# First attention of an 8-core transformer megakernel: scores through the product of the query and key weights

## The chip, the cores and the metric

The kernel runs on the 8 cores of one Trainium2 chip. Each core computes one sequence of the batch of eight and talks to no other core. The metric is the device time in microseconds (us) of the slowest core.

## The reference, cut to what matters

Four blocks follow each other, each as `x = x + layernorm(block(layernorm(x)))`: an attention with a small convolution on its values, a feed-forward block with ternary weights, a retention-like attention, and a block of mixtures of experts. One sequence has T = 2048 tokens and D = 1024 features. The change concerns the first block:

```python
qkv = x @ W_qkv + b_qkv                      # x is the layernormed input here
q, k, v = jnp.split(qkv, 3, axis=-1)
scores = jnp.einsum('bid,bjd->bij', q, k) * (1.0 / np.sqrt(d))
scores = jnp.where(mask, scores, -jnp.inf)   # causal
A = jax.nn.softmax(scores, axis=-1)
C = w0 * v_prev + w1 * v + w2 * v_next       # v one token back, here, one token ahead
out = jnp.einsum('bij,bjc->bic', A, C) - diagA[:, :, None] * (w2 * v_next)
```

The second block needs the mean of |W1| and |W2| (4096 x 1024 each) before its weights can be made ternary. These sums are taken during the first block.

## The kernel before, in words

The program is written by hand for five engines, each with its own list of instructions, which wait for each other through semaphores. Within an engine everything runs in the order of the list, so a waiting instruction holds up all that stands behind it.

**Opening.** SyncE loads x in eight pieces of 1 MB (256 tokens each). VectorE takes the statistics of each tile of 128 tokens (L1008, L1021), GpSimd turns them into a scale and a shift (L1725 to L1727), ScalarE applies them (`n_apply`, L1438), TensorE transposes the tile (`n_transposes`, L419), and VectorE copies the transpose out of PSUM into `n1_fm`, in which features lie on partitions (L1025). A group of four tiles is called tg.

**Projections.** `qkv_group(n, tg)` (L430) multiplies 128 columns of `W_qkv` with the 512 tokens of one tg: 8 matmuls of 512 columns into one of three PSUM buffers, which ScalarE empties (`qkv_evict`, L1449 values, L1452 keys, L1455 queries). n runs over 24 blocks of columns, in the order 2 value, 2 key, 2 query blocks. Blocks 0 to 3 are taken tg by tg with the opening; blocks 4 to 23 follow with all four tg each. The weights come in 12 pieces of 256 columns through a double buffer, by GpSimd's queue with a cast to bf16.

**Convolution.** For each of the eight blocks fc of value features VectorE makes `cfm` and `dfm`, each 128 x 2048, from `v_sb` (four instructions, L1032 to L1036). There is one buffer of each. TensorE transposes them in four blocks of eight transposes (`conv_transposes(fc, q)`, L442), and VectorE copies each block out (L1043) into `C_tm` and `D_tm`. `cfm` for the next fc is made only when all four blocks of this fc are transposed. The table `conv_at = {4: 0, 6: 1, 8: 2, 11: 3, 14: 4, 17: 5, 20: 6, 23: 7}` says beside which n the transposes of which fc stand.

**Sums of |W|.** 64 pieces of 512 KB are loaded by SyncE, and ScalarE sums each (`abs_sum`, L1432): one after every second group of blocks 4 to 23 (NQ = 40 in all), the rest in the attention loop (`abs_tiles`): one in each of its first four iterations, then two.

**Attention loop** (`it` from 0 to 16). TensorE makes the scores of 128 queries against all keys up to them (L491, from `q_fm` and `k_fm`), ScalarE takes the exponential (L1517), TensorE transposes the probabilities (L480), ScalarE copies them out (`PT1`, L1492), and TensorE multiplies them with `C_tm` (L517). VectorE adds the diagonal term and the first residual (L1111, L1130) on `xin`, four buffers of x that GpSimd loads again from the moment at which the last projection group is done. The loop hands over to the feed-forward block: ScalarE waits for the last x1 (`s_x1m`) ahead of its first gelu (L1551).

Of the kernel before, what the change touches and what calls it, by code (L numbers as in the profile page):

```python
# [12 lines left out]
T = 2048  # L13
# [59 lines left out]
def build():  # L73
# [24 lines left out]
    bqs = sb("bqs", [128, 8], F32)  # L98
    npii = sb("npii", [128, 16], F32)
# [170 lines left out]
    with ExitStack() as z:  # L270
# [6 lines left out]
                                          sem("q_bias_scaled"), sem("vconv_loaded"))  # L277
    s_x = [sem("x_loaded%d" % k) for k in range(4)]
    s_u = [sem("p1_loaded%d" % k) for k in range(NSLOT1)]
    s_abs = sem("abs_summed")  # L280
    s_t = [sem("p2_loaded%d" % k) for k in range(NSLOT)]
# [4 lines left out]
    s_w = [sem("wqkv_loaded%d" % k) for k in range(2)]  # L286
# [38 lines left out]
    s_x3r = [sem("x3_loaded%d" % k) for k in range(4)]  # L325
# [9 lines left out]
    def chunk(n):  # L335

        m = n // 2
        return m % 3, m // 3 * 2 + n % 2

    def qkv_count(n, tg):  # L340

        return 4 * tg + n if n < 4 else 4 * n + tg

    def v_count(fc):
        return qkv_count(fc // 2 * 6 + fc % 2, 3) + 1

    conv_at = {4: 0, 6: 1, 8: 2, 11: 3, 14: 4, 17: 5, 20: 6, 23: 7}
# [62 lines left out]
    def tensor_program(t):  # L410
# [3 lines left out]
        def n_transposes(i):  # L414
# [3 lines left out]
            for c in range(ND):  # L418
                ins = t.transpose(ps_tr[i % 2][:, c * 128:(c + 1) * 128], n0t[i % 2][:, c * 128:(c + 1) * 128], idbf[:])  # L419
            ins.then_inc(s_tr, 1)  # L420

        def qkv_group(n, tg):
            m, k = n // 2, qkv_count(n, tg)
            o = (m % 2) * 2048 + (n % 2) * 128
            if n % 2 == 0 and tg == 0:
                t.wait_ge(s_w[m % 2], 16 * (m // 2 + 1))
            if k >= 3:
                t.wait_ge(s_qev, k - 2)
            for kc in range(ND):
                ins = t.matmul(ps_qkv[k % 3][:], wbuf[:, o + kc * 256:o + kc * 256 + 128],  # L430
# [3 lines left out]
        def conv_transposes(fc, q):  # L434
            c = 4 * fc + q
            if q == 0:
                t.wait_ge(s_cb, fc + 1)
            if c >= 2:
                t.wait_ge(s_cev, c - 1)
            src = cfm if q < 2 else dfm  # L440
            for j in range(8):
                ins = t.transpose(ps_ct[c % 2][:, j * 128:(j + 1) * 128],  # L442
                                  src[:, (q % 2) * 1024 + j * 128:(q % 2) * 1024 + (j + 1) * 128], idbf[:])
            ins.then_inc(s_ct, 1)

# [1589 lines left out]
```

## Time and profile before

| | before |
|---|---|
| median of 3 runs | 2450.31 us (2450.04 to 2453.55) |
| profiled execution, its own time | 2448.34 us |
| its span on the slowest core (core 5) | 2446.6 us |
| spans of the 8 cores | 2431.9 to 2446.6 us |
| TensorE matmul busy | 2117.4 us (87%) |
| VectorE, ScalarE, GpSimd busy | 1136.1, 747.9, 308.7 us |
| first transposes of x; first projection group | 13.84, 36.62 us |
| first scores | 259.33 us |

The span runs from the first to the last instruction of the core. The profiled execution is 2 us shorter than the median. Each stage has its own limit, so the shares of the whole span say little about one stage.

### The profile page before, as it was taken

The page shows a single profiled execution, that of the slowest core. Times are in us where ns is not written, and L with a number is a line of the kernel's source. Part 1 is how long each engine was busy: PE and PEld are TensorE (multiplying, and loading weights), DVE is VectorE, ACT ScalarE, POOL GpSimd, SP SyncE. Part 2 cuts the span into 40 slices and gives each one's busy share as a digit, 9 for nine tenths or more (in the row PEclk, how much of TensorE's full clock was granted, in tenths as well). Part 3 has the DMA queues.
Part 4 walks back from the last instruction along what each step waited for, and adds up shares of the span by engine and source line. Part 5 has one row for each costly group of instructions (what it writes and reads, how often), then busy time and mean ns, then how long its engine had stood idle before and what let it go on. Part 6 is the DMA issues. An engine that isn't in the chain of part 4 may idle for free.

```text
span 2446.6 us, 34159 instructions; the slowest of 8 cores (2431.9 to 2446.6 us)
## 1 busy us (share of the span) xinstructions
PE 2117.4 (87%) x11840; PEld 1057.9 (43%) x11840; DVE 1136.1 (46%) x1872; ACT 747.9 (31%) x1111; POOL 308.7 (13%) x672
## 2 busy tenths in 40 slices
PE   3799798999999975567677667999999999999996
PEld 1355354444444432344344344444444444444442
DVE  3444676666666656564664566222212221122245
ACT  2366564433333221322311476311111111111122
POOL 2300332100000044221220111000000000000023
PEclk9899999999999996698898899999999999999998
DMA  6367763522222193300000600311213121111024
GB/s 172 45 173 173 232 207 128 131 70 75 77 73 70 44 126 71 62 36 1 35 30 7 104 1 1 69 35 35 46 24 70 25 45 35 35 35 35 35 94 147
DMA packets 98597, 177.92 MB, mean 73 GB/s; under 512 B 31728, under 2 KB 46080, under 8 KB 98432
## 3 DMA queue, kind: packets, MB, share of 16 engines
q0 software_dynamic: 64512, 66.68, 15.8%
q1 hardware_dynamic: 33920, 109.06, 14.0%
q8 instruction: 100, 1.64, 0.3%
q14 instruction: 65, 0.53, 0.1%
HBM read 199.88 MB, written 25.17 MB: 92 GB/s over the span
## 4 chain that ended last, share of the span: by engine, by line
PE 74%; DVE 10%; issue 6%; ACT 4%; DMA 3%; POOL 3%; DVEq 0%; POOLq 0%; ACTq 0%; SPq 0%
PE ps_m L988 16%; PE ps_i5a L909 9%; PE ps_h L595 9%; PE ps_i5b L909 9%; PE ps_y L625 8%; PE ps_qkv L430 7%; PE ps_pj L650 6%; DVE bst L1008 4%; PE ps_o L517 2%; PE ps_s L491 2%; PE ps_om L893 1%; ACT n1b L1592 1%; PE ps_w L554 1%; ACT q_fm L1677 1%; DMA bq_pp<-L_attn_b_qkv 1%
## 5 line engine op out<-in xcount | busy, mean ns | idle before, releaser
L1415 DVE SCALAR_TENSOR_TENSOR X<-ps_m,rw_tm,X 128x512 f32<-128x512 f32 x256 | 190.9, 750 | 651.2 <-PE ps_m L988 651.2
L988 PE MATMUL ps_m<-w2b,hm 128*128 128x512 bf16 x2048 | 447.5, 379 | 1.9 <-DVE X L1415 1.9
L988 PEld LDWEIGHTS ps_m<-w2b,hm 128*128 128x128 bf16 x2048 | 200.0, 98 | 244.3 <-issue 3.2
L625 PE MATMUL ps_y<-w2c,hf 128*128 128x512 bf16 x1024 | 232.6, 385 | 22.4 <-DVE X L1186 22.4
L909 PE MATMUL ps_i5a<-q_fm,w1b 128*128 128x512 bf16 x1024 | 235.6, 384 | 7.6 <-ACT hm L1645 7.6
L595 PE MATMUL ps_h<-q_fm,w1c 128*128 128x512 bf16 x1024 | 236.8, 383 | 1.4 <-ACT w1c L1526 1.4
L909 PE MATMUL ps_i5b<-q_fm,w1b 128*128 128x512 bf16 x1024 | 231.4, 379 | 2.0 <-ACT hm L1645 2.0
L1645 ACT ACTIVATE hm<-ps_i5a 128x1024 bf16<-128x1024 f32 x64 | 65.5, 1023 | 535.3 <-PE ps_i5a L909 535.3
L1186 DVE TENSOR_TENSOR X<-X,ps_y 128x512 f32<-128x512 f32 x224 | 152.5, 687 | 127.5 <-PE ps_y L625 127.3
L650 PE MATMUL ps_pj<-wqkv,n1b 128*128 128x384 bf16 x1024 | 189.9, 339 | 17.3 <-DVE acc L1219 15.6
L430 PE MATMUL ps_qkv<-n_fm,wbuf 128*128 128x512 bf16 x768 | 181.6, 394 | 17.9 <-DVE n_fm L1025 10.1
L1551 ACT ACTIVATE hf<-ps_h,b_pp 128x512 bf16<-128x512 f32 x128 | 88.0, 688 | 323.3 <-PE ps_h L595 323.2
L625 PEld LDWEIGHTS ps_y<-w2c,hf 128*128 128x128 bf16 x1024 | 99.3, 99 | 142.2 <-issue 32.7
L909 PEld LDWEIGHTS ps_i5a<-q_fm,w1b 128*128 128x128 bf16 x1024 | 101.1, 99 | 131.5 <-issue 14.0
L909 PEld LDWEIGHTS ps_i5b<-q_fm,w1b 128*128 128x128 bf16 x1024 | 100.1, 98 | 122.5 <-issue 2.5
L595 PEld LDWEIGHTS ps_h<-q_fm,w1c 128*128 128x128 bf16 x1024 | 99.6, 99 | 115.8 <-issue 6.5
L650 PEld LDWEIGHTS ps_pj<-wqkv,n1b 128*128 128x128 bf16 x1024 | 99.5, 101 | 84.9 <-issue 32.1
L430 PEld LDWEIGHTS ps_qkv<-n_fm,wbuf 128*128 128x128 bf16 x768 | 75.5, 101 | 107.8 <-issue 31.3
L1645 ACT ACTIVATE hm<-ps_i5b 128x1024 bf16<-128x1024 f32 x64 | 65.5, 1024 | 146.5 <-PE ps_i5b L909 146.5
L1008 DVE BATCH_NORM_STATS2 bst<-X 128x6 f32<-128x512 f32 x160 | 102.0, 679 | 5.6 <-DVE X L1186 1.7
L1104 DVE SCALAR_TENSOR_TENSOR wtb<-tw,taus,thr 128x1024 bf16<-128x1024 f32 x64 | 82.2, 1284 | 11.3 <-DVE thr L1101 11.1
L1219 DVE SCALAR_TENSOR_TENSOR acc<-ps_pj,rw_tm,acc 128x384 f32<-128x384 f32 x96 | 59.3, 618 | 60.4 <-PE ps_pj L650 58.9
(304 smaller groups left out, 2250.6 us busy)
## 6 DMA issues: line engine op xcount, KB each, us to landing
wabs<-L_ffn_W SPq DMA_DIRECT2D x64, 512.0 KB, 4.5
tw<-L_ffn_W SPq DMA_DIRECT2D x64, 512.0 KB, 4.0
w1b<-L_ffn_w POOLq DMA_DIRECT2D x8, 2048.0 KB, 13.9
w2b<-L_ffn_w POOLq DMA_DIRECT2D x8, 2048.0 KB, 13.5
xs<-L_attn_x SPq DMA_DIRECT2D x8, 1024.0 KB, 8.8
xin<-L_attn_x POOLq DMA_DIRECT2D x16, 512.0 KB, 6.3
x_sc<-xin POOLq DMA_DIRECT2D x16, 512.0 KB, 5.7
xr<-x_sc SPq DMA_DIRECT2D x16, 512.0 KB, 3.5
```

Of the source, the lines that this page charges most:

```text
L430: ins = t.matmul(ps_qkv[k % 3][:], wbuf[:, o + kc * 256:o + kc * 256 + 128], n1_fm[:, kc * T + tg * 512:kc * T + (tg + 1) * 512], start=(k ...
L595: ins = t.matmul(ps_h[ic][:], w1c[c % 2][:, dc * 512 + ic * 128:dc * 512 + (ic + 1) * 128], act_fm[:, dc * T + g_ * 512:dc * T + (g_ + 1) ...
L625: ins = t.matmul(ps_y[k % 3][:], hf[n % 2][:, ic * 512 + u * 128:ic * 512 + (u + 1) * 128], w2c[c % 2][:, ic * 1024 + half * 512:ic * 1024 ...
L650: ins = t.matmul(ps_pj[k % 2][:], n1b[p // 4 % 2][:, cc * 512 + (p % 4) * 128:cc * 512 + (p % 4 + 1) * 128], wqkv[:, e * 3072 + cc * 384:e ...
L909: ins = t.matmul(ps_i5[ipr % 2][:, half * 512:(half + 1) * 512], w1b[:, o + cc * 1024 + ic * 128:o + cc * 1024 + (ic + 1) * 128], act_fm[: ...
L988: ins = t.matmul(ps_m5[k % 4][:], hm[n % 2][:, ic * 512 + u * 128:ic * 512 + (u + 1) * 128], w2b[:, o + ic * 1024 + half * 512:o + ic * 10 ...
L1008: ins = v.bn_stats(bst[:, 12 * u + 6 * half:12 * u + 6 * half + 6], src[:, half * 512:(half + 1) * 512])
L1104: v.scalar_tensor_tensor(wtb[j % 2][:], twa, taus[:, 2 * m:2 * m + 1], thr[:], ALU.is_gt, ALU.add).then_inc(s_wt, 1)
L1186: v.tensor_add(dd, dd, ps_y[k % 3][:]).then_inc(s_yadd, 1)
L1415: v.scalar_tensor_tensor(dd, ps_m5[k % 4][:], rw2_tm[:, i * 8 + e:i * 8 + e + 1], dd, ALU.mult, ALU.add).then_inc(s_mev, 1)
L1551: s.activation(hf[n % 2][:, ic * 512:(ic + 1) * 512], ps_h[ic][:], AF.Gelu, bias=b1_pp[:, c * 4 + ic:c * 4 + ic + 1]).then_inc(s_hev, 1)
L1645: s.activation(hm[n % 2][:, ipr * 1024:(ipr + 1) * 1024], ps_i5[ipr % 2][:], AF.Gelu).then_inc(s_mg, 1)
```

## The change

The score of query i against key j is (n_i Wq + bq)(n_j Wk + bk)', up to the scale. The terms that hold bk are the same for all j in a row, and softmax drops them. What is left is n_j · (M' n_i + Wk bq), with M = Wq Wk'. The changed kernel computes M once (1024 x 1024), then the queries n M, and the scores against `n1_fm` itself. Keys are no longer projected.

- **Values first.** `v_group(fc, tg)` projects all eight value blocks for each tg. The transposes of the next four x tiles stand between its groups (one after fc 1, 3, 5, 7), `n_apply` of a tile on ScalarE after the eviction of fc 0, 2, 4, 6. Value weights come in three pieces (256, 256 and 512 columns), with no double buffer.
- **Weight transposes.** Wk and Wq are loaded as they lie (four pieces of 2 MB read), and their 16 blocks are transposed on TensorE (`qk_weight_transposes(c)`, 8 transposes each): 12 during the last value groups, with VectorE copying out, 4 in the product, with ScalarE copying out.
- **Product.** `qk_product(a)`: 16 groups of 8 matmuls of 512 columns. `qk_bias` makes Wk bq with 64 matmuls of 2 columns. Here also the convolution transposes of fc 0 stand.
- **Queries.** `q_group(fc, tg)`: 32 groups, with `conv_transposes(fc + 1, tg)` behind each of the first 28.
- **q/k/v bias** is loaded as 24 contiguous rows and transposed by one matmul, where a load of 3072 single elements stood. GpSimd no longer waits for it.
- **Sums of |W|**: NQ = 36, four buffers instead of two. One sum stands after the four last pairs of product groups and after every query group. The first load waits for the last value group. The loads of sums 36 and 37 wait for the last query group, and all of `abs_tiles` are two per iteration.
- **Memory**: the attention's `P1`, `PT1`, `o_sb` and `xin` move to the place where the keys were. ScalarE's waits for the last x1 ahead of the first gelu, and for stored x1 ahead of the second feed-forward group, are gone; VectorE waits for stored x1 in the second group.

```diff
@@ tensor_program
+        for tg in range(4):
             t.wait_ge(s_trev, 4 * tg + 4)
-            for n in range(4):
-                qkv_group(n, tg)
-        for n in range(4, 24):
+            for fc in range(ND):
+                v_group(fc, tg)
+                if tg < 3 and fc % 2 == 1:
+                    n_transposes(4 * tg + 4 + fc // 2)
+                if tg == 2 and fc >= 4:
+                    qk_weight_transposes(fc - 4)
+                if tg == 3:
+                    qk_weight_transposes(4 + fc)
+        for a in range(ND):
+            qk_product(a)
+            if a == 0:
+                qk_bias()
+            if a < 4:
+                qk_weight_transposes(12 + a)
+            if a in (4, 5):
+                conv_transposes(0, 2 * (a - 4))
+                conv_transposes(0, 2 * (a - 4) + 1)
+        for fc in range(ND):
             for tg in range(4):
-                qkv_group(n, tg)
-                if n in conv_at:
-                    conv_transposes(conv_at[n], tg)
+                q_group(fc, tg)
+                if fc < 7:
+                    conv_transposes(fc + 1, tg)
@@ vector_program
+        for j in range(NT):
+            n1_copy(j)
+            if j + 4 < NT:
+                x_stats(j + 4)
+            if j == 13:
+                weight_evict(0)
+            if j == 14:
+                weight_evict(1)
+                weight_evict(2)
+        for c in range(3, 12):
+            weight_evict(c)
@@ scalar_program
+        for tg in range(4):
+            for fc in range(ND):
+                v_evict(fc, tg)
+                if tg < 3 and fc % 2 == 0:
+                    n_apply(4 * tg + 4 + fc // 2)
+        for fc in range(ND):
             for tg in range(4):
-                qkv_evict(n, tg)
-                if tg % 2 == 1:
-                    abs_sum(2 * (n - 4) + tg // 2)
+                q_evict(fc, tg)
+                abs_sum(4 + 4 * fc + tg)
@@ gpsimd_program
-            if i == 1:
-                g.wait_ge(s_bql, 16)
-                g.tensor_scalar(bqs[:], bq_pp[:, 0:8], 1.0 / 32.0, 0.0, ALU.mult, ALU.add).then_inc(s_bq, 1)
+            if i in (3, 4, 5, 6):
+                qk_weights(i - 3)
-        g.wait_ge(s_qp, 96)
+        g.wait_ge(s_qp, 80)
+        g.wait_ge(s_abs, NQ)
         for i in range(4):
             xin_load(i)
@@ sync_program
+            if k == 0:
+                q.wait_ge(s_qp, 32)
+            if k == NQ:
+                q.wait_ge(s_qp, 80)
+            if p >= 0:
+                q.wait_ge(s_abs, p + 1)
```

**TensorE, between two blocks of convolution transposes, before** (`ps_ct` with `cfm` or `dfm` are the transposes, `ps_qkv` the projections, x8 is one group):

```order
L442 MATMUL ps_ct<-idbf,cfm 128x128 x8
L430 MATMUL ps_qkv<-n_fm,wbuf 128x512 x8
L442 MATMUL ps_ct<-idbf,cfm 128x128 x8
L430 MATMUL ps_qkv<-n_fm,wbuf 128x512 x8
L442 MATMUL ps_ct<-idbf,dfm 128x128 x8
L430 MATMUL ps_qkv<-n_fm,wbuf 128x512 x8
L442 MATMUL ps_ct<-idbf,dfm 128x128 x8
L430 MATMUL ps_qkv<-n_fm,wbuf 128x512 x72
L442 MATMUL ps_ct<-idbf,cfm 128x128 x8
```

**The same place now**, with the waits (`conv_made` is the signal that VectorE has made `cfm` and `dfm`):

```order
L498 MATMUL ps_ct<-idbf,dfm 128x128 [waits conv_evicted]
L498 MATMUL ps_ct<-idbf,dfm 128x128 x7
L484 MATMUL ps_qkv<-n_fm,mqk_69 128x512 [waits qkv_evicted]
L484 MATMUL ps_qkv<-n_fm,mqk_69 128x512 x3
L484 MATMUL ps_qkv<-n_fm,mqk_70 128x512 x4
L498 MATMUL ps_ct<-idbf,cfm 128x128 [waits conv_made,conv_evicted]
L498 MATMUL ps_ct<-idbf,cfm 128x128 x7
```

Between the last block of `dfm` transposes of one fc and the first block of `cfm` transposes of the next stood 9 groups (at other fc 5); now one group stands there.

**TensorE, opening, now** (`ps_tr` are the transposes of x, `wv_b` the value weights):

```order
L504 MATMUL ps_k<-idf,bqr 128x24
L426 MATMUL ps_tr<-idbf,n0t_58 128x128 x8
L426 MATMUL ps_tr<-idbf,n0t_59 128x128 x8
L426 MATMUL ps_tr<-idbf,n0t_60 128x128 x8
L426 MATMUL ps_tr<-idbf,n0t_61 128x128 x8
L436 MATMUL ps_qkv<-n_fm,wv_b 128x512 x16
L426 MATMUL ps_tr<-idbf,n0t_58 128x128 x8
L436 MATMUL ps_qkv<-n_fm,wv_b 128x512 x16
```

Before, four transposes of x and four groups followed each other; now one transpose block follows every two groups, and a tg has eight groups.

## Rows read from the trace of the kernel before

**Rows 1.** The page: the chain that ended last, by line.

```profile
PE ps_m L988 16%; PE ps_i5a L909 9%; PE ps_h L595 9%; PE ps_i5b L909 9%; PE ps_y L625 8%; PE ps_qkv L430 7%; PE ps_pj L650 6%; DVE bst L1008 4%; PE ps_o L517 2%; PE ps_s L491 2%; PE ps_om L893 1%; ACT n1b L1592 1%; PE ps_w L554 1%; ACT q_fm L1677 1%; DMA bq_pp<-L_attn_b_qkv 1%
```

**Rows 2.** Timeline of TensorE, opening: start, us, engine, line, operation, idle before.

```profile
36.62 8.97 PE L430 MATMUL ps_qkv<-n_fm,wbuf 128*128 128x512 bf16 x32 [1.73 <-DVE n_fm L1025]
...
100.95 3.57 PE L430 MATMUL ps_qkv<-n_fm,wbuf 128*128 128x512 bf16 x8 [7.78 <-DMA wbuf<-L_attn_W_qkv]
```

**Rows 3.** Timeline of all engines, opening.

```profile
29.22 0.20 POOL L1731 TENSOR_SCALAR bqs<-bq_pp 128x8 f32<-128x8 f32 x1 [16.72 <-DMA bq_pp<-L_attn_b_qkv]
...
32.39 1.24 ACT L1438 ACTIVATE n0t<-xs,nmH,rsH 128x1024 bf16<-128x1024 f32 x1 [0.17 <-POOL nmH L1727]
```

**Rows 4.** DMA queues from 4 to 20 us, and landing times of x and of the weights.

```profile
q1 hardware_dynamic: 1040, 4.00, 84.6%
q0 software_dynamic: 793, 0.41, 20.5%
...
DMA to landing us min/median/max: 18.2/18.2/18.2
...
wbuf<-L_attn_W_qkv POOLq DMA_DIRECT2D x1, 512.0 KB, 22.2
```

**Rows 5.** Timeline of TensorE, projections with convolution transposes, and the first scores.

```profile
137.43 0.61 PE L442 MATMUL ps_ct<-idbf,cfm 128*128 128x128 bf16 x8
137.88 1.89 PE L430 MATMUL ps_qkv<-n_fm,wbuf 128*128 128x512 bf16 x8
...
143.95 0.61 PE L442 MATMUL ps_ct<-idbf,dfm 128*128 128x128 bf16 x8
...
257.77 0.61 PE L442 MATMUL ps_ct<-idbf,dfm 128*128 128x128 bf16 x8
259.33 0.61 PE L491 MATMUL ps_s<-k_fm,q_fm 128*128 128x128 bf16 x8 [0.94 <-DVE D_tm L1043]
```

**Rows 6.** Timelines of VectorE and TensorE around one making of cfm.

```profile
112.67 0.21 DVE L1049 TENSOR_TENSOR simsq<-sim_b 128x64 f32<-128x64 bf16 x1
...
114.97 0.75 DVE L1032 TENSOR_SCALAR cfm<-v_sb,wv_pp 128x2048 bf16<-128x2048 bf16 x1
...
121.56 0.61 PE L442 MATMUL ps_ct<-idbf,cfm 128*128 128x128 bf16 x8 [0.97 <-DVE cfm L1036]
...
144.67 0.69 DVE L1043 COPY D_tm<-ps_ct 128x1024 bf16<-128x1024 bf16 x1 [1.48 <-PE ps_ct L442]
145.28 0.15 DVE L1059 TENSOR_SCALAR nrm<-ps_k 1x16 f32<-1x16 f32 x1
```

**Rows 7.** Busy time by stretch: PE, PEld, DVE, ACT, POOL, then granted clock, DMA share, GB/s.

```profile
160.00:180.00 20.00, 20.00 (x119) 10.20 (x118) 7.62 (x8) 13.09 (x23) 0.87 (x1) 1.00 0.65 181
...
284.00:286.00 2.00, 0.00 (x0) 0.00 (x0) 1.85 (x4) 1.24 (x1) 1.58 (x5) 1.00 0.36 135
286.00:288.00 2.00, 1.86 (x11) 1.20 (x12) 1.36 (x4) 1.49 (x3) 1.54 (x4) 0.57 0.92 268
```

**Rows 8.** Timeline of TensorE, attention loop after an idle gap.

```profile
286.14 0.92 PE L508 MATMUL ps_n<-idbf,n2t 128*128 128x128 bf16 x8 [4.04 <-ACT n2t L1498]
286.85 3.29 PE L517 MATMUL ps_o<-C_tm,PT 128*128 128x512 bf16 x8
289.98 0.44 PE L480 MATMUL ps_at<-idbf,P 128*128 128x128 bf16 x5
```

**Rows 9.** Timeline of ScalarE, start of the attention loop.

```profile
261.88 0.26 ACT L1492 ACTIVATE PT<-ps_at 128x128 bf16<-128x128 bf16 x1
...
271.10 1.06 ACT L1432 ACTIVATE wabs<-wabs 128x1024 f32<-128x1024 f32 x1 [7.60 <-DMA wabs<-L_ffn_W]
```

**Rows 10.** Timeline of ScalarE, end of the attention loop.

```profile
435.20 1.28 ACT L1551 ACT_TABLE_LOAD   x1 [3.59 <-DVE xin L1130]
```

**Rows 11.** Groups: ScalarE's |W| sums, 84 to 259 us; the page's weight loads of L430.

```profile
L1432 ACT ACTIVATE wabs<-wabs 128x1024 f32<-128x1024 f32 x40 | 42.0, 1049 | 6.4 <-DMA wabs<-L_ffn_W 6.3
...
L430 PEld LDWEIGHTS ps_qkv<-n_fm,wbuf 128*128 128x128 bf16 x768 | 75.5, 101 | 107.8 <-issue 31.3
```

More of the change, by code:

```diff
@@ L285, in build @@
         sem(n) for n in ("x_stats", "x_rstd", "ln_applied", "ln_transposed", "ln_evicted")]
-    s_w = [sem("wqkv_loaded%d" % k) for k in range(2)]
+    s_w = [sem("wv_loaded%d" % k) for k in range(3)]
+    s_wn = [sem("wqk_loaded%d" % k) for k in range(4)]
+    s_wqe = sem("wq_late_evicted")
     s_qp, s_qev = sem("qkv_psum"), sem("qkv_evicted")
@@ L429, in qkv_group, with qk_weight_transposes @@
             for kc in range(ND):
-                ins = t.matmul(ps_qkv[k % 3][:], wbuf[:, o + kc * 256:o + kc * 256 + 128],
+                ins = t.matmul(ps_qkv[k % 3][:], wv_b[:, kc * 1024 + fc * 128:kc * 1024 + (fc + 1) * 128],
+                               n1_fm[:, kc * T + tg * 512:kc * T + (tg + 1) * 512], start=(kc == 0), stop=(kc == ND - 1))
+            ins.then_inc(s_qp, 1)
+        def qk_weight_transposes(c):
+            if c % 4 == 0:
+                t.wait_ge(s_wn[c // 4], 16)
+            if c in (12, 13):
+                t.wait_ge(s_cev, 12)
+            elif c > 13:
+                t.wait_ge(s_wqe, c - 13)
+            elif c >= 2:
+                t.wait_ge(s_cev, c - 1)
+            for j in range(8):
+                ins = t.transpose(ps_ct[c % 2][:, j * 128:(j + 1) * 128],
+                                  wnat[c // 4][:, (c % 4) * 1024 + j * 128:(c % 4) * 1024 + (j + 1) * 128], idbf[:])
+            ins.then_inc(s_ct, 1)
@@ new lines, in qk_product @@
+        def qk_product(a):
+            if a == 0:
+                t.wait_ge(s_cev, 8)
+            if a < 4:
+                t.wait_ge(s_cev, 9 + a)
+            else:
+                t.wait_ge(s_wqe, a - 3)
+            for half in range(2):
+                k = 32 + 2 * a + half
+                t.wait_ge(s_qev, k - 2)
+                for cc in range(ND):
+                    ins = t.matmul(ps_qkv[k % 3][:], wqT[a // 4][:, (a % 4) * 1024 + cc * 128:(a % 4) * 1024 + (cc + 1) * 128],
+                                   wkT[:, cc * 1024 + half * 512:cc * 1024 + (half + 1) * 512],
+                                   start=(cc == 0), stop=(cc == ND - 1))
+                ins.then_inc(s_qp, 1)
@@ new lines, in qk_bias, with q_group @@
+        def qk_bias():
+            t.wait_ge(s_bq, 1)
+            for b in range(ND):
+                for cc in range(ND):
+                    ins = t.matmul(ps_k[:, 96 + 2 * b:98 + 2 * b], wkT[:, cc * 1024 + b * 128:cc * 1024 + (b + 1) * 128],
+                                   bqhl[:, 2 * cc:2 * cc + 2], start=(cc == 0), stop=(cc == ND - 1))
+            ins.then_inc(s_bt, 1)
+        def q_group(fc, tg):
+            k = 48 + 4 * fc + tg
+            t.wait_ge(s_qev, 48 if k == 48 else k - 2)
+            for kc in range(ND):
+                m, o = mrow(kc)
+                ins = t.matmul(ps_qkv[k % 3][:], m[:, o + fc * 128:o + (fc + 1) * 128],
@@ L491, in scores @@
                     t.matmul(ps_s[:, w0:w1], q_fm[:, kc * T + i * 128:kc * T + (i + 1) * 128],
-                             k_fm[:, kc * T + w0:kc * T + w1], start=(kc == 0), stop=(kc == ND - 1 and not last))
+                             n1_fm[:, kc * T + w0:kc * T + w1], start=(kc == 0), stop=(kc == ND - 1 and not last))
             t.matmul(ps_s[:, W - 128:W], idbf[:], mneg[:], start=False, stop=True).then_inc(s_sps, 1)
@@ L1172, in vector_program @@
                 ternary(9 + 2 * n)
+            if n == 1:
+                for k in range(3):
+                    v.wait_ge(s_xst[k], 64)
             if n == 31:
@@ L1459, in scalar_program @@
+        for i in range(4):
             n_apply(i)
```

289 lines of the change are left out of this document (155 added, 134 removed).

## The prediction

> **What bounds the kernel now.** I read the chain that ended last first [rows 1]. It is TensorE nearly all the way, and only the projection part of it, L430 with 7% of the span, is touched. What the reader is to see next is where TensorE waits in that part. In the opening it waits for the bias: GpSimd sits 16.72 us behind a load of 3072 single elements [rows 3], so the first group starts at 36.62, and the first matmuls run at half pace [rows 2]. A second hole of 7.78 us, for weights, stands ahead of 100.95 [rows 2]. From there to the end at 257.77 TensorE is full: 20.00 us busy in 20, clock 1.00 [rows 5, 7]. The unit of this stretch is one group (8 matmuls) with one block of 8 transposes: from 137.43 to 143.95 there are three, so 2.17 us each, of which 0.45 are the transposes and 1.73 the group [rows 5]. The third thing to see is the making of `cfm`. VectorE starts it at 114.97 and TensorE's transposes start at 121.56: 6.59 us [rows 6]. Before that stand the last transposes (143.95), VectorE's copy 0.72 us later (144.67) and 0.61 until the next instruction (145.28) [rows 5, 6]. So from the last transposes of one fc to the first of the next lie 7.92 us at least. Before, nine or five groups cover it.
>
> All sums are made on the profiled execution (2448.3 us, span 2446.6) and moved to the median, 2450.3. About 0.2% (5 us) is what a measurement can tell from no change.
>
> **TensorE's work.** 768 matmuls of 512 columns become 640: 16 groups fewer, 27.7 us. 16 blocks of weight transposes come in, 7.1 us. The 64 matmuls of 2 columns have no row; each loads its own 128x128 weights. A transpose does that too in 0.055 us, a weight load alone takes 0.101 [rows 11]: 3.5 to 6.5 us, and I take 3.5, since transposes are the nearer row. Work falls by 17 us. The time depends on the waits.
>
> **Opening and values.** The small bias row load takes the bias off the path. x tiles 0 to 3 are ready as before, but the copy of tile 3 stands behind the statistics of tile 6, which needs the fourth x load, landing 18.2 us after its issue at about 3.4 [rows 4]: with statistics and copy, 25 us. The first weights landed 22.2 us after 2.76 [rows 4]; they are issued 2 us sooner now, beside one more x load. First group at 26.0.
> - 32 groups 55.3, 12 blocks of x transposes and 12 of weight transposes 10.7: 66.0 us.
> - Each x transpose after an odd fc waits for `n_apply`, which stands behind an eviction: 0.3 + 0.6 + 1.24 + 0.2 us against one group of 1.73, 0.6 us missing. Ten such, 6.0 us.
> - At the start of tg 1, 2, 3 the last tile has to be copied first, 1.2 us each, less the cover of one block: 3.2 us.
> - Start at half clock: 32 matmuls took 8.97 where 4 x 1.73 + 0.17 would do [rows 2]: 1.9 us.
> - The third weight piece is needed at about 36. By 27 us the queues have moved 6 MB of x and value pieces one and two follow; 2 MB more bring its landing to about 38.5: 2.4 us.
>
> Sum 79.5, so the product starts at 105.5.
>
> **Product.** Up to the last transposes of fc 0: 12 groups 20.8, biases 3.5, seven blocks 3.1: 27.4 us. VectorE then copies (0.97 after two blocks in a row, 0.61), makes what it made from 112.67 to 114.97 (2.3) and the query bias (0.8), and then `cfm` (6.59) [rows 6]: the first transposes of fc 1 start 38.6 us after the product's start, at 144.1. TensorE would be there 1 us sooner, so nothing else counts.
>
> **Queries.** Here lies the term that decides. Behind the last transposes of each fc stands one group, then the wait for `cfm`. The pace is VectorE's: 7.92 us, then three units, 6.52: 14.4 us for each fc, of which TensorE idles 5.75. That comes six times (fc 2 to 7): 86.6 us, where the work alone is 52. Then the clock. After an idle gap of 4.04 us it fell (0.57 from 286 to 288) [rows 7, 8], and from 286.14 to 289.98 ran what takes 2.17 us: 1.7 us lost; the start lost 1.9. Six gaps, 1.85 each: 11.1 us. The rest: 6.5 for fc 1, 1.6 because the last `cfm` waits for ScalarE's `kpow`, small matmuls 0.6, and the last block and four groups 7.4. Sum 113.8; the end comes at 257.9, against 257.77 + 0.45 = 258.2 [rows 5]. So the whole gain of the opening (the bias, the weights) and of 17 us less work is paid back in six waits: -0.3 us.
>
> ScalarE has an eviction (0.69) and a sum (1.05 + 0.19 [rows 11]) in each unit, 1.9 of 2.17 us, with a pause of 6 us per fc: hidden. 512 KB per sum at four per 16 us is half of what the queues moved: hidden.
>
> **Attention start.** Before, the first probabilities were copied out at 261.88, and then ScalarE waited until 271.10 for a piece of |W| that landed behind the four `xin` loads [rows 9]. Now pieces 36 and 37 are issued only at the end of the queries and both stand ahead of the first copy. 36 has 2 us of lead over `xin`, 37 lands with it: first copy some 5 us later. But the wait at 271 (12.9 after the end) was the one that counted, and 38 and 39 reach that point at about +15. Four more sums are 5 us of ScalarE. Bounds: nothing, and 6 us. I take 2, as VectorE's chain of 7.5 us per tile sets the pace soon after.
>
> **End of the loop.** ScalarE waited 3.59 us for the last x1 before the gelu table [rows 10]; the h matmuls end 0.9 us before that. Gain 0.9. VectorE's new wait for stored x1 comes 15 us after the stores: nothing; were they late, the adds of the second group and behind them TensorE would wait.
>
> **Sum**: -0.3 + 2.0 - 0.9 = +0.8 us: 2451 us.
>
> **Rivals.**
> - *The clock stays up* in the six gaps. For: a gap of 5.75 us comes after 8.7 us of full work, and at 284 to 286, two us into a gap, it still read 1.00 [rows 7]. Against: it had fallen after 4.04. Price -11.1: 2440 us. The Trainium skill's page TensorE: Matmul & The Clock Gate (Why this matters for your kernels) says that idle gaps of a few us between bursts bring the clock back to half; by that rule the forecast stands, and the gap at 286 agrees.
> - *The opening goes smoothly*: weights on time, first group at 24.7, half of the small waits covered. -8: 2443 us.
> - *Slower: the value weights come late.* From 4 to 20 us SyncE's queue moved 4.00 MB and GpSimd's 0.41 MB written, 0.82 read [rows 4]: five to one for x. Two more x loads are issued early now, since ScalarE is no longer held up. If GpSimd's queue gets only its fifth until they are done, the first piece lands at 29 and the third at 46: 3 us at the start, 8 more at fc 4, 1.9 for a fallen clock, less the 2.4 counted: +11, 2462 us. It decides as soon as the third piece lands after 36; each us behind is a us. The Trainium skill's page DMA: Bandwidth & Descriptors (Queues, rings and completion order) says that an engine takes turns between its queues by packets. By that rule the third piece, whose rows are twice as long, would fare twice as well as the first two, and the price be nearer +5, 2456.
> - *The chain of `cfm` does not bind* (copies and making overlap after all): TensorE's work alone, 67.7 + 35.6 us behind 105.5: -49, 2402 us. Against it: one buffer, and `conv_made` stands in the list right behind one group.
>
> **How the numbers follow.** Forecast 0.45, own range 2443 to 2459 (the sum's small terms, the attention start from nothing to 6). Clock stays 0.16, smooth opening 0.14, late weights 0.22, no chain 0.03. Faster by over 5 us: 0.09 + 0.13 + 0.11 + 0.03 = 0.36. Slower: 0.12 + 0.18 = 0.30. Within: 0.34. The range takes in all but the no-chain case and the outer parts of the late and smooth ones: 2436 to 2465.
>
> **What would show it.** Right: between the last `dfm` and the next `cfm` transposes one group and an idle gap of 5 to 6 us until VectorE's `cfm`, six times; clock half behind each; queries' end at 258. First value group near 26, product near 105. Wrong: no such gaps; groups of 8 at 1.73 us right behind them; a wait for `wv_b` of over 5 us; a first copy of `PT` more than 15 us behind the queries' end.

## The result

The changed kernel takes 2457.48 us (median of 26 runs); the kernel before, run beside it, 2450.18. The ratio is 1.0046, 95% interval 1.0025 to 1.0068: slower by 6 to 17 us, where 0.8 was forecast. In about a third of its runs two of the eight cores took some 20 us longer at a lower clock than the rest, which the ratio holds; without these runs the difference is near 7 us. The profiled execution took 2455.01 us, its slowest core (core 6) 2453.4 us from first to last instruction. All rows of after below are of that core.

Where the time stands, as means over the eight cores of one profiled execution each (us; "again" is a second profile of the changed kernel, from the runs of experiment 5). "Last" rows give the start of the last matmul, some 0.4 us ahead of its end; "queries' end" below is the second row:

| | before | after | again |
|---|---|---|---|
| first projection group | 36.5 | 24.7 | 24.8 |
| last matmul of the projections starts | 256.4 | 257.9 | 257.8 |
| last matmul of the attention loop's scores starts | 399.5 | 405.2 | 405.5 |
| first matmul of the second feed-forward product (`ps_y`) | 451.1 | 456.7 | 457.1 |
| last matmul of it starts | 935.0 | 938.1 | 940.0 |
| last matmul of the program starts | 2424.7 | 2429.6 | 2431.2 |

So the opening wins 12 us and the queries have lost them again by 258; 4.2 (again: 4.6) us more are lost in the attention loop.

**Opening.** Timeline of TensorE, after (start, duration, both in us, then engine, line, operation, and in brackets the idle time before it and who ended it):

```profile
24.33 5.95 PE L436 MATMUL ps_qkv<-n_fm,wv_b 128*128 128x512 bf16 x16 [3.46 <-DMA wv_b<-L_attn_W_qkv]
...
31.87 3.61 PE L436 MATMUL ps_qkv<-n_fm,wv_b 128*128 128x512 bf16 x16 [1.14 <-DMA wv_b<-L_attn_W_qkv]
...
38.91 3.62 PE L436 MATMUL ps_qkv<-n_fm,wv_b 128*128 128x512 bf16 x9 [2.39 <-DMA wv_b<-L_attn_W_qkv]
```

These answer to [rows 2], where the first group stood at 36.62 behind the bias. The bias is off the path; what TensorE waits for now are the three pieces of the value weights, with 3.46, 1.14 and 2.39 us. The product starts at 106.81:

```profile
106.81 3.62 PE L466 MATMUL ps_qkv<-wkT,wqT 128*128 128x512 bf16 x16
110.27 1.74 PE L475 MATMUL ps_k<-bqhl,wkT 128*128 128x2 bf16 x64
111.87 0.61 PE L451 MATMUL ps_ct<-idbf,wnat 128*128 128x128 bf16 x8
```

The 64 matmuls of two columns take 1.60 us from start to start of what follows, 25 ns each with their weights.

**Queries.** Timeline of TensorE, after, one whole fc:

```profile
157.50 1.01 PE L498 MATMUL ps_ct<-idbf,cfm 128*128 128x128 bf16 x8 [5.56 <-DVE cfm L1135]
158.31 3.62 PE L484 MATMUL ps_qkv<-n_fm,mqk 128*128 128x512 bf16 x8
161.72 0.85 PE L498 MATMUL ps_ct<-idbf,cfm 128*128 128x128 bf16 x8
162.41 1.89 PE L484 MATMUL ps_qkv<-n_fm,mqk 128*128 128x512 bf16 x8
...
166.31 0.61 PE L498 MATMUL ps_ct<-idbf,dfm 128*128 128x128 bf16 x8
166.75 1.89 PE L484 MATMUL ps_qkv<-n_fm,mqk 128*128 128x512 bf16 x8
174.27 1.01 PE L498 MATMUL ps_ct<-idbf,cfm 128*128 128x128 bf16 x8 [5.63 <-DVE cfm L1135]
```

and of VectorE in the same stretch:

```profile
167.02 0.69 DVE L1142 COPY D_tm<-ps_ct 128x1024 bf16<-128x1024 bf16 x1 [1.48 <-PE ps_ct L498]
167.63 0.15 DVE L1162 TENSOR_SCALAR nrm<-ps_k 1x16 f32<-1x16 f32 x1
167.71 0.73 DVE L1131 TENSOR_SCALAR cfm<-v_fm,wv_pp 128x2048 bf16<-128x2048 bf16 x1
168.37 0.74 DVE L1132 TENSOR_SCALAR dfm<-v_fm,wv_pp 128x2047 bf16<-128x2047 bf16 x1
169.21 2.35 DVE L1133 SCALAR_TENSOR_TENSOR cfm<-v_fm,wv_pp,cfm 128x2047 bf16<-128x2047 bf16 x1
171.67 2.35 DVE L1135 SCALAR_TENSOR_TENSOR cfm<-v_fm,wv_pp,cfm 128x2047 bf16<-128x2047 bf16 x1
```

Read them together. TensorE finishes the last `dfm` transposes at 166.8, does its one group, and stands idle for 5.63 us while VectorE copies (0.69) and then makes `cfm` in four instructions, 167.71 to 174.02. Then the first group takes 3.62 us in place of 1.89. The clock shows why (rows as in [rows 7]: stretch, busy time of PE, PEld, DVE, ACT, POOL, granted clock, DMA share, GB/s):

```profile
150.00:155.00 5.00, 1.94 (x12) 0.73 (x9) 4.48 (x5) 3.31 (x6) 0.00 (x0) 1.00 0.79 228
155.00:160.00 5.00, 2.50 (x12) 1.43 (x13) 2.94 (x2) 0.00 (x0) 0.00 (x0) 0.54 0.41 126
160.00:165.00 5.00, 5.00 (x31) 2.70 (x30) 0.84 (x2) 2.33 (x5) 0.00 (x0) 0.78 0.06 8
165.00:170.00 5.00, 3.64 (x23) 1.72 (x21) 3.41 (x6) 4.10 (x8) 0.00 (x0) 1.00 0.68 207
```

The granted clock is at its lower level (1.2 GHz) behind the gap and back at 2.4 GHz from the second group on. This comes at 157.50, 174.27, 191.12, 208.20, 225.15 and 243.52: six gaps of 4.9 to 6.9 us, 16.8 to 17.1 us from one to the next but for the last, where VectorE waits for `kpow`.

**Attention start.** Timeline of ScalarE, after (answers to [rows 9]):

```profile
266.51 1.06 ACT L1538 ACTIVATE wabs<-wabs 128x1024 f32<-128x1024 f32 x1 [4.34 <-DMA wabs<-L_ffn_W]
...
267.81 1.06 ACT L1538 ACTIVATE wabs<-wabs 128x1024 f32<-128x1024 f32 x1 [0.15 <-DMA wabs<-L_ffn_W]
...
268.87 0.26 ACT L1607 ACTIVATE PT<-ps_at 128x128 bf16<-128x128 bf16 x1
...
282.83 0.47 ACT L1607 ACTIVATE PT<-ps_at 128x384 bf16<-128x384 bf16 x1
```

The first copy of `PT` stands behind two sums of |W| whose data came late, and so do the next three. The two profiles shown ([rows 9] is core 5) have their queries' end at different times, so I compare means over the cores, counted from each core's own queries' end: the first copy starts at 8.0 us (before 4.3), the third at 21.7 (before 16.9). VectorE, which adds the diagonal term to each tile next (`o_sb<-D_tm`), starts its first at 9.5 us (before 6.1), the second at 17.4 (16.3), the third at 27.1 (24.4), the fourth at 36.0 (32.4). So most of the first delay is made up by the second tile; what stays comes with the third and fourth.

### The profile page after: what moved, and what is told of

Read it like the earlier page. It is cut to its first block, busy times and chain, and to the rows that moved or that the text cites. A ratio compares the mean times of both kernels' runs of the same rounds, so it can differ in the third digit from the quotient of the medians.

```text
span 2453.4 us, 34291 instructions; the slowest of 8 cores (2439.7 to 2453.4 us)
## 1 busy us (share of the span) xinstructions
PE 2123.9 (87%) x11906; PEld 1064.0 (43%) x11906; DVE 1145.6 (47%) x1889; ACT 738.8 (30%) x1099; POOL 308.1 (13%) x665
## 4 chain that ended last, share of the span: by engine, by line
PE 72%; DVE 11%; issue 6%; ACT 5%; DMA 3%; POOL 3%; DVEq 0%; POOLq 0%; ACTq 0%; SPq 0%
PE ps_m L1061 16%; PE ps_i5a L982 9%; PE ps_i5b L982 9%; PE ps_h L668 9%; PE ps_y L698 8%; PE ps_pj L723 6%; DVE bst L1081 3%; PE ps_qkv L484 2%; PE ps_o L590 2%; PE ps_s L564 2%; PE ps_qkv L436 2%; PE ps_om L966 2%; DMA wv_b<-L_attn_W_qkv 1%; ACT q_fm L1789 1%; PE ps_w L627 1%
## 5 line engine op out<-in xcount | busy, mean ns | idle before, releaser
L723 PE MATMUL ps_pj<-wqkv,n1b 128*128 128x384 bf16 x1024 | 195.4, 345 | 16.5 <-DVE acc L1325 14.6
L982 PEld LDWEIGHTS ps_i5a<-q_fm,w1b 128*128 128x128 bf16 x1024 | 101.8, 100 | 133.9 <-issue 17.9
L1757 ACT ACTIVATE hm<-ps_i5b 128x1024 bf16<-128x1024 f32 x64 | 65.5, 1024 | 146.5 <-PE ps_i5b L982 146.5
L966 PE MATMUL ps_om<-op_b,afm 128*128 128x512 bf16 x256 | 65.3, 403 | 11.9 <-DMA op_b<-L_ffn_o_proj 8.3
L590 PE MATMUL ps_o<-C_tm,PT 128*128 128x512 bf16 x272 | 65.3, 396 | 10.9 <-ACT PT L1607 10.5
```

The lines of the kernel that those rows point to most:

```text
L590: ins = t.matmul(ps_o[:, half * 512:(half + 1) * 512], PT1[:, j * 128:(j + 1) * 128], C_tm[:, j * D + half * 512:j * D + (half + 1) * 512] ...
L723: ins = t.matmul(ps_pj[k % 2][:], n1b[p // 4 % 2][:, cc * 512 + (p % 4) * 128:cc * 512 + (p % 4 + 1) * 128], wqkv[:, e * 3072 + cc * 384:e ...
L966: ins = t.matmul(ps_om[:, half * 512:(half + 1) * 512], afm[i % 2][:, e * 128:(e + 1) * 128], op_b[:, e * 1024 + half * 512:e * 1024 + (ha ...
L982: ins = t.matmul(ps_i5[ipr % 2][:, half * 512:(half + 1) * 512], w1b[:, o + cc * 1024 + ic * 128:o + cc * 1024 + (ic + 1) * 128], act_fm[: ...
L1757: s.activation(hm[n % 2][:, ipr * 1024:(ipr + 1) * 1024], ps_i5[ipr % 2][:], AF.Gelu).then_inc(s_mg, 1)
```

## The experiments

The kernels 1 to 4 ran on one chip beside the kernel before, 5 to 8 on another, 9 and 10 later on the first again. "Stretch" is from the queries' end to the start of the last matmul of the scores, mean over the cores: 143.1 us before, 147.4 after. Within one profile it differs by 1 to 2.6 us (standard deviation) from core to core, so means of eight that differ by less than 1 us say nothing.

**1. Less making.**

```diff
-            ch.link(v.tensor_scalar_mul(dfm[:, 0:T - 1], vc[:, 1:T], wv_pp[:, fc * 3 + 2:fc * 3 + 3]))
-            ch.link(v.scalar_tensor_tensor(cfm[:, 1:T], vc[:, 0:T - 1], wv_pp[:, fc * 3:fc * 3 + 1],
-                                           cfm[:, 1:T], ALU.mult, ALU.add))
-            v.scalar_tensor_tensor(cfm[:, 0:T - 1], vc[:, 1:T], wv_pp[:, fc * 3 + 2:fc * 3 + 3],
-                                   cfm[:, 0:T - 1], ALU.mult, ALU.add).then_inc(s_cb, 1)
+            v.tensor_scalar_mul(dfm[:, 0:T - 1], vc[:, 1:T], wv_pp[:, fc * 3 + 2:fc * 3 + 3]).then_inc(s_cb, 1)
```

> Leaves out both neighbour terms of the convolution (the two scalar_tensor_tensor instructions that add to cfm); everything else stays. Theory (VectorE's chain from the last dfm transposes to the next cfm sets the pace of the queries): the making shrinks by some 4.9 us, each of the six gaps of 5 to 7 us falls under 1 us, TensorE's clock reads 1.00 in the queries, and six times (4.9 + 1.85) = 40 us go: about 0.984 of the changed kernel's time, queries' end near 219. Rival (the gaps are hidden elsewhere, or ScalarE or the loads take over as the pace of the queries): less than 15 us.

This kernel leaves out the two neighbour terms of the convolution, so its result is not the reference's; it serves the timing alone. Ratio 0.9854 (0.9831 to 0.9878), median 2411.77 us. Queries' end at 213.3 in place of 257.9: 44.6 us. On core 3 the clock is 1.00 in every 5 us from 145 to 210; the gaps are under 0.8 us, but for the last with 2.0. The theory holds, and by more than it asked.

**2. Two buffers, same work.**

```diff
+    cfm2 = at("cfm2", [128, T], BF16, REG4)
+    dfm2 = at("dfm2", [128, T], BF16, REG4 + 4096)
+    cfs = [cfm2 if fc in (2, 4, 6) else cfm for fc in range(ND)]
+    dfs = [dfm2 if fc in (2, 4, 6) else dfm for fc in range(ND)]
...
             for q in range(4):
...
                               ps_ct[d % 2][:].rearrange("p (j c) -> p j c", j=8)).then_inc(s_cev, 1)
+                if 1 <= fc < 7:
+                    conv_make(fc + 1, q)
```

`conv_make` holds the four instructions of the making: both `tensor_scalar_mul` at q 0, one neighbour term each at q 1 and 2.

> Full computation. A second pair of cfm and dfm (over the transposed key weights, which are free once the product is done) for fc 2, 4 and 6, and VectorE makes the next fc's pair between the four copies of this one's. Theory: VectorE's work for one fc (four copies of some 0.6 and 6.3 us of making, 8.8) is about TensorE's (8.7), so the gaps go but for under 0.5 us each, the clock stays at 1.00, queries' end near 222: some 37 us less than the changed kernel, some 30 less than the kernel before. Rival (it isn't the single buffer but VectorE's amount of work): the gaps shrink by less than half, under 20 us.

Ratio 0.9843 (0.9826 to 0.986), median 2409.77 us; queries' end at 211.4, 46.5 us sooner. Timeline of VectorE with two buffers, core 5:

```profile
161.29 0.69 DVE L1159 COPY C_tm<-ps_ct 128x1024 bf16<-128x1024 bf16 x1 [0.30 <-PE ps_ct L502]
161.90 0.74 DVE L1141 TENSOR_SCALAR cfm<-v_fm,wv_pp 128x2048 bf16<-128x2048 bf16 x1
162.56 0.75 DVE L1142 TENSOR_SCALAR dfm<-v_fm,wv_pp 128x2047 bf16<-128x2047 bf16 x1
163.48 0.69 DVE L1159 COPY C_tm<-ps_ct 128x1024 bf16<-128x1024 bf16 x1 [0.17 <-PE ps_ct L502]
164.09 2.34 DVE L1144 SCALAR_TENSOR_TENSOR cfm<-v_fm,wv_pp,cfm 128x2047 bf16<-128x2047 bf16 x1
166.60 0.69 DVE L1159 COPY D_tm<-ps_ct 128x1024 bf16<-128x1024 bf16 x1 [0.17 <-DVE cfm L1144]
167.21 2.34 DVE L1147 SCALAR_TENSOR_TENSOR cfm<-v_fm,wv_pp,cfm 128x2047 bf16<-128x2047 bf16 x1
169.47 0.68 DVE L1159 COPY D_tm<-ps_ct 128x1024 bf16<-128x1024 bf16 x1
170.62 0.69 DVE L1159 COPY C_tm<-ps_ct 128x1024 bf16<-128x1024 bf16 x1 [0.47 <-PE ps_ct L502]
```

The same four makings and four copies, now 9.33 us from one fc to the next, without a pause of over half a us. From fc 2 on TensorE's gaps are 0.4 us or less. Nothing was made cheaper; the single buffer and the order that it forces were at fault. I had expected 37 us, with the clock at 1.85 per fc; the trace of after gives a gap of some 5.6 and 2.4 for the clock. That it beats experiment 1, which leaves work out, shows the single buffer's share: there making still waits for the transposes.

**3 and 4. The clock alone.** TensorE's idle time is filled with work for nothing, after the first query group of fc 1 to 6:

```diff
                 q_group(fc, tg)
+                if tg == 0 and 1 <= fc < 7:
+                    fill()
```

where `fill` is 20 matmuls of `n1_fm[:, 0:128]` with `n1_fm[:, 0:512]` in 3, and 72 transposes of `n1_fm[:, 0:128]` in 4.

> Adds 20 matmuls of 512 columns into an unused PSUM bank (4.3 us at full clock) behind the first query group of fc 1 to 6, where TensorE idles 5 to 7 us; nothing waits for them. The chain stays as it is, only the clock changes. Theory (the clock falls because of the gap, and this costs 1.85 us for each of six): granted clock 1.00 in the queries, 11 us less than the changed kernel. Rival (the lost clock lies on nothing that counts, or the full half clock is not got back by filling): no difference within 3 us, or slower.

> The same fill as with the matmuls, but by 72 transposes of 128x128 (some 4.1 us). If transposes keep the clock as matmuls do: the same 11 us less. If the chip doesn't count them as activity: granted clock 0.8 in the queries as in the changed kernel, transposes of twice the length in the fill (8 us instead of 4), which then reach past the gap: 0 to 10 us slower than the changed kernel.

Experiment 3: ratio 0.9998 (0.9965 to 1.0032), median 2444.6. Experiment 4: 0.9977 (0.9967 to 0.9987), median 2441.19. In both the queries' end is at 244.8, 13.1 us sooner than in the changed kernel, and the later stages keep it. (By the ratios the gain is 12 and 17 us; the interval of experiment 3 overlaps the changed kernel's, that of 4 does not.) TensorE with the transposes, core 2 (of one group's eight matmuls a record is missing):

```profile
165.69 4.18 PE L504 MATMUL ps_tr<-idbf,n_fm 128*128 128x128 bf16 x72
171.49 0.61 PE L498 MATMUL ps_ct<-idbf,cfm 128*128 128x128 bf16 x8 [1.62 <-DVE cfm L1141]
172.15 1.67 PE L484 MATMUL ps_qkv<-n_fm,mqk 128*128 128x512 bf16 x7
...
185.91 0.61 PE L498 MATMUL ps_ct<-idbf,cfm 128*128 128x128 bf16 x8 [0.91 <-DVE cfm L1141]
...
230.67 1.01 PE L498 MATMUL ps_ct<-idbf,cfm 128*128 128x128 bf16 x8 [2.92 <-DVE cfm L1141]
```

The pace is 14.4 us per fc, the forecast's own figure for VectorE's chain at full clock. The sixth gap, where VectorE waits for `kpow`, is longer than the fill: 2.6 us stay idle with the matmuls and 2.9 with the transposes, and behind it the clock fell all the same on three and on four of the eight cores (here the block takes 1.01 us again). On the cores where it stayed up throughout, 101.8 us pass from the first transposes of fc 1 to the queries' end, against 115.8 in the changed kernel. So the two parts of the loss separate: the clock is 14 us, 2.3 for each gap, and the waits themselves are the other 32 of the 46. In the first five gaps the transposes kept the clock at 1.00 just as the matmuls did, so that expectation's second case fell. The Trainium skill's page TensorE: Matmul & The Clock Gate (Part 4: PE-mode transpose) says that transposes do not engage the full clock as they don't count as busy in the same way; in this kernel 72 of them, with idle times of 0.9 to 1.7 us behind, did keep it, and the measurement decides.

**5. The changed kernel again**, as a measure for the next three.

> The changed kernel itself, on the same chip as the next three, as their measure: 1.0046 times the kernel before, interval 1.0025 to 1.0068; queries' end near 258, last scores of the loop near 405.

Ratio 1.0049 (1.0035 to 1.0063). Stretch 147.7 us.

**6. Two pieces of |W| sooner.**

```diff
-        return k % 4 if k < NQ else (4, 5, 2, 3)[k % 4]
+        return k % 4 if k < NQ else (2, 3, 4, 5)[k % 4]
...
-            if k == NQ:
+            if k == NQ + 2:
                 q.wait_ge(s_qp, 80)
```

> Full computation. Pieces 36 and 37 of the absolute sums go to buffers 2 and 3, which come free during the last query groups, and are loaded then instead of at the queries' end; 38 and 39 take the two other buffers. Theory (the attention loop starts late because ScalarE, ahead of its first copies of PT, waits for |W| pieces that share the queues with the four xin loads): PT(0) is copied some 5 us sooner, and the stretch from the queries' end to the last scores, 147.3 us in the changed kernel and 143.1 before, shrinks by 1.5 to 3 us; 38 and 39 still come with xin. Rival (the loss lies in the later sums, two in each of the first four tiles instead of one): under 0.5 us.

A miss: ratio 1.0054 (1.0032 to 1.0075), stretch 149.5 us, 1.8 longer than the changed kernel's 147.7. Timeline of ScalarE, core 6:

```profile
258.30 1.05 ACT L1538 ACTIVATE wabs<-wabs 128x1024 f32<-128x1024 f32 x1
...
261.37 1.06 ACT L1538 ACTIVATE wabs<-wabs 128x1024 f32<-128x1024 f32 x1 [1.09 <-DMA wabs<-L_ffn_W]
...
266.74 1.06 ACT L1538 ACTIVATE wabs<-wabs 128x1024 f32<-128x1024 f32 x1 [4.23 <-DMA wabs<-L_ffn_W]
...
267.80 0.26 ACT L1607 ACTIVATE PT<-ps_at 128x128 bf16<-128x128 bf16 x1
```

But the edit moved no piece forward. Buffer 2 is free only once piece 34 is summed, so piece 36 is issued 0.5 us behind the queries' end, as in experiment 5. Piece 37 waits for the sum of 35, which stands at 258.30, and is issued at 2.3 us where it was issued at 0.8; it lands at 9.6 us on the mean over the cores, 2.5 later. `PT(0)`, which stands behind its sum, is later by as much: 10.8 us behind the queries' end, against 8.3. The four `xin` loads take 15.2 us to land, against 14.1. So this run doesn't test what sooner pieces would bring; it shows what one later piece costs.

**7. Four more sums beside the product.**

```diff
-    NQ = 36
+    NQ = 40
...
-        return range(NQ + 2 * it, min(64, NQ + 2 * it + 2))
+        a = NQ + it + max(0, it - 4)
+        return range(a, min(64, a + (1 if it < 4 else 2)))
...
-            else:
-                abs_sum(a - 4)
+            if a >= 2:
+                for k in range(*((0, 1), (1, 2), (2, 4), (4, 6), (6, 7), (7, 8))[a - 2]):
+                    abs_sum(k)
```

> Full computation. Eight sums instead of four beside the product of the weights, so that only 24 are left for the attention loop, one in each of its first four tiles, as in the kernel before. Theory (four more sums and four more loads in the first tiles are what the loop loses): the stretch from the queries' end to the last scores comes back to the kernel before's 143.1, some 4 us less. Rival (the loss is that pieces are issued together with xin, however many there are): at most 1.5 us.

Stretch 144.6 us, 3.1 less than the changed kernel's 147.7 (its expectation said some 4, down to 143.1). ScalarE, core 3, whose queries' end is at 257.8:

```profile
261.99 1.06 ACT L1539 ACTIVATE wabs<-wabs 128x1024 f32<-128x1024 f32 x1 [1.18 <-DMA wabs<-L_ffn_W]
263.05 0.26 ACT L1609 ACTIVATE PT<-ps_at 128x128 bf16<-128x128 bf16 x1
...
270.12 0.48 ACT L1609 ACTIVATE PT<-ps_at 128x384 bf16<-128x384 bf16 x1
```

As a mean over the cores the third copy of `PT` starts 13.4 us behind the queries' end instead of 21.7. Ratio 1.003 (1.0018 to 1.0043), 0.0019 under experiment 5's 1.0049; that is 4.7 us, though the two intervals overlap. So having one piece instead of two to wait for and to sum ahead of each of the first four copies is worth 3 of the 4 us, and experiment 9 finds the same again beside 2 (147.6 to 144.4). The run doesn't tell the pieces' loads from their 1.2 us each on ScalarE. It does not come from `xin`: its loads land no sooner than in experiment 5 (14.6 us on the mean, against 14.1), and the pieces asked for in the first 2.3 us are as many. The last 1.5 us stay open; VectorE starts its fourth tile at 32.4 as before, and falls behind with the fifth to seventh (57.2 us at the seventh, against 55.6).

**8. ScalarE's wait for x1 put back** (`s.wait_ge(s_x1m, 16)` ahead of the gelus).

> Puts back ScalarE's wait for the last x1 ahead of the gelus, which the change had taken out. Theory (as in the forecast's sum): 0.9 us slower than the changed kernel, from the last scores to the first h matmuls as before (30.4 us) instead of 30.9. Rival (what the changed kernel wins back in the feed-forward block comes from elsewhere, the loads of x1 at its end): within 0.5 us.

Ratio 1.004 (1.0027 to 1.0053) beside 1.0049: no loss. The first `ps_h` matmul comes as expected, 30.4 us behind the last scores with the wait and 30.8 and 31.0 without it. But from the last scores to the first `ps_y` matmul pass 51.9 us with the wait, 51.4 and 51.6 without it, and 51.6 before. Without it, the gelu table load waits for TensorE's `ps_h` instead (2.52 us, at 442.58 in the changed kernel, core 6), and the transition takes as long.

**9 and 10. The parts that helped, together.** Two buffers as in 2 and the sums as in 7:

> Full computation. Both parts that helped alone: the second pair of cfm and dfm, and eight sums beside the product. The attention loop's start and the queries don't touch each other, so the gains should add: queries' end near 211.4 as with the two buffers alone, from there to the last scores 144.6 instead of 147.6 us, 0.983 of the kernel before. Rival (with the queries 47 us shorter, the pieces come as fast as the queues carry them, and more of them in the product delay its weights): no gain over the two buffers alone (0.9843).

Ratio 0.9823 (0.9806 to 0.984), median 2406.37 us. Queries' end 211.2, stretch 144.4: the gains add.

```diff
     def abs_tiles(it):
-        return range(NQ + 2 * it, min(64, NQ + 2 * it + 2))
+        if it < 3:
+            return range(0)
+        a = NQ + 2 * (it - 3) + min(it - 3, 2)
+        return range(a, min(64, a + (3 if it < 5 else 2)))
...
                 q.wait_ge(s_qp, 80)
+                q.wait_ge(s_o, 1)
...
         for i in range(NT):
+            if i == 4:
+                g.dma_start(out=b2_bc[:], in_=inp["L0_ffn_b2"].broadcast_to([128, D])).then_inc(s_rows, 16)
```

> Full computation. As e8_buffers_sums, and the first |W| piece of the loop is only issued when the first tile is attended, with no sum in the first three tiles and three in each of the next two, and the 512 KB of the broadcast bias row are loaded from the fifth tile on: xin has the queues to itself. Theory (the amount of data asked for together with xin is what the loop's start loses): xin lands some 7 us after its issue instead of 14, ScalarE copies PT(0) to PT(2) without a DMA wait, and the stretch from the queries' end to the last scores falls to 138 to 141 us, below the kernel before's 143.1. Rival (VectorE's chain of 7.5 us per tile sets the pace there anyway): 143 to 145.

ScalarE no longer waits for a piece: `PT` is copied at 214.21, 217.56 and 222.24. `xin` lands 7.0 us after its issue on the mean. Yet the stretch is 144.3 us, against 144.4 in experiment 9: the number that the rival named. VectorE, core 6, shows how far its cause reaches:

```profile
217.25 1.28 DVE L1236 SCALAR_TENSOR_TENSOR o_sb<-D_tm,npii,ps_o 128x1024 f32<-128x1024 bf16 x1 [0.53 <-DVE npii L1200]
...
224.81 1.25 DVE L1236 SCALAR_TENSOR_TENSOR o_sb<-D_tm,npii,ps_o 128x1024 f32<-128x1024 bf16 x1
...
232.38 1.25 DVE L1236 SCALAR_TENSOR_TENSOR o_sb<-D_tm,npii,ps_o 128x1024 f32<-128x1024 bf16 x1
...
247.46 1.26 DVE L1236 SCALAR_TENSOR_TENSOR o_sb<-D_tm,npii,ps_o 128x1024 f32<-128x1024 bf16 x1
...
254.50 1.29 DVE L1255 SCALAR_TENSOR_TENSOR xin<-o_sb,rsA,xin 128x1024 f32<-128x1024 f32 x1 [2.51 <-POOL rsA L1907]
...
257.40 1.26 DVE L1236 SCALAR_TENSOR_TENSOR o_sb<-D_tm,npii,ps_o 128x1024 f32<-128x1024 bf16 x1
```

For the first five tiles each costs VectorE some 7.56 us, with waits of 0.6 us at most, and that sets the pace. There this kernel is ahead: VectorE starts its fifth tile 36.7 us behind the queries' end (mean over the cores), against 40.4 in experiment 9 and 40.1 before. It loses that lead with the sixth, which starts at 47.5, against 48.7 and 47.8. In these tiles VectorE waits, and ScalarE has the three sums that the edit moved there ahead of the fourth and the fifth copy of `PT`. Whether these sums take the lead away is not shown; VectorE's chain alone does not. This kernel had too few runs for a ratio (2399.79 us its fastest), so it ran again, on another chip:

> The same kernel as e11_xin_first, whose runs left a single undisturbed time (2399.8 us). If its gain over e8_buffers_sums is real: 0.981 or less of the kernel before. If the loop's start is set by VectorE's chain, as its profile says (144.3 us from the queries' end to the last scores against 144.4), only what the later stages give by chance: 0.982, the same as e8_buffers_sums.

Ratio 0.9809 (0.9794 to 0.9823), median 2400.9 us: the fastest version of this study. Its stretch is 144.5; the 5 us under experiment 9 come behind the attention loop (the last `ps_y` matmul starts at 888.8 and 887.1 in its two profiles, against 890.9), where no experiment looked, and the intervals of the two overlap.

## Why the prediction was right and wrong

The main mechanism was right, and two terms of the sum were too small. Forecast 2451 in a range of 2436 to 2465; measured 2457.5. That it came this near is in part luck: the small matmuls and the first group were put too high, and that hides some 3 us of what the value part, the clock and the attention start were put too low.

- *Opening and values.* First group 26.0 forecast, 24.7 measured on average (24.33 on core 6); third piece of weights 2.4 and 2.39; product at 105.5 and 106.8. The value part is 3.0 us longer than forecast (82.5 on core 6), and the earlier start pays for about half of that; 1.1 us are the wait for the second piece, which the sum lacks. Of the smooth opening only the first group's 24.7 came. The rival of late weights did not come.
- *Product.* Weights and transposes as forecast; the 64 small matmuls were put at 3.5 us and take 1.6. They were priced from the transposes' 55 ns. The Trainium skill's page TensorE: Matmul & The Clock Gate (Wait — 56ns, not 53.3ns?) states that start to start never falls below some 25 ns however few the columns; 1.60 us for 64 agrees.
- *Queries.* The chain of `cfm` sets the pace, one group and one gap of 5 to 6 us per fc, six times: as forecast, and shown by experiments 1 and 2. The rival "no chain" falls. *The clock* was undersized: 11.1 us forecast, 14 by experiments 3 and 4. I took the loss per gap from [rows 8], 1.7 us over one block of transposes and eight matmuls, and from the start. In the queries the group loses 1.73 and the blocks on either side of it 0.40 and 0.24 (1.01 and 0.85 in place of 0.61), 2.4 together; 14 over six gaps is 2.3. "The clock stays up" falls with it. Together: queries +1.0 us (the 1.5 between the last groups, less the block of 0.45 that followed the last one before), not -0.3.
- *Attention start.* The failing step: "I take 2, as VectorE's chain of 7.5 us per tile sets the pace soon after", bounds 0 and 6. It cost 4.2 us (4.6 in the second profile). The first copy's delay was forecast well, 5 us against 3.7 as a mean (5.4 on core 6), and it is not what counted. The step let VectorE's chain swallow the rest, but the third and fourth copies stand behind two late pieces each as well, and VectorE waits for TensorE there (5.75 us ahead of the first tile, 1.84 ahead of the third on core 6). Experiment 7 shows that one piece instead of two per copy is worth 3 of the 4 us. VectorE's chain sets the pace for the first five tiles only in experiment 10.
- *End of the loop.* -0.9 forecast, nothing found (experiment 8): the h matmuls' lead is gone by the first `ps_y`, where ScalarE waits for TensorE instead.
- *What stays open.* In the feed-forward block the changed kernel wins back 2.5 us in one profile and 1.0 in the other; at its end VectorE waits for reloaded x1, a wait that varies from core to core. Later stages lose 1.5 to 1.8. No experiment was made on either.

Forecast sum: -0.3 + 2.0 - 0.9 = +0.8. Measured, as means over the cores: +1.5 (queries, to the last group), +4.2 (loop, from there), -0.1 (its end), -2.5 and +1.8 (behind it), +4.9 us; in the second profile +6.5.

Why the change does not pay: TensorE's work fell by some 19 us (17 in the forecast, less what the small matmuls were put too high) and its start came 12 us sooner, but seven of the convolution's eight makings had stood beside 20 blocks of projections with 80 groups (n from 4 to 23), and now stand beside eight with 32. VectorE's 6.3 us of making and TensorE's transposes exclude each other while there is one buffer. With a second one the same change is worth 1.6% (experiment 2), and 1.8% with the sums moved as well (experiment 9).

## To carry to other kernels

When work is taken off the bottleneck engine, list which other engines' chains it had covered, and set each chain against what is left beside it; a single buffer between two engines makes their times add instead of overlap. Price an idle gap of the matmul engine with everything that runs at half clock behind it, not with one group. And where an engine takes everything in order, count at the start of a stage how many late pieces of data stand ahead of each step that others wait for: having one piece fewer ahead of each step helped at once (experiment 7), one piece asked for 1.5 us later hurt (6).

## What the runs showed of the hardware

- Transposes through TensorE held the granted clock at 1.00 as well as matmuls did (experiment 4: 72 in 4.18 us, idle times of 0.9 to 1.7 us behind them, clock 1.00 from 145 to 230), while the waits of 4.9 to 5.7 us that they filled had brought it to half. With 2.6 us idle (experiment 3) and 2.9 us (experiment 4) behind a fill, it fell on three and on four of the eight cores.
- Filling idle time of the matmul engine with useless work brought the queries' end 13 us forward without any other edit; an idle gap of 5 to 7 us had cost 2.3 us of half clock behind it.
- A matmul of 2 columns with new 128x128 weights costs 25 ns when 64 follow each other.
